# Eight-core two-layer transformer kernel: new order of the steps in both attention pipelines

## The diff under test

It reorders steps on all engines and splits some PSUM tiles; the arithmetic stays.

- Start: chunks 0 to 3 of the projection weights are done for each token group as soon as it is normalised (before: chunk 0 only); the second weight load is issued at the start. The convolution transposes are spread over other chunks.
- Weight sums: 40 beside the projections, 24 in the first attention.
- First attention: threshold sums, limits and the first ternary tiles are computed in its last iterations; ternary input tiles have 5 buffers instead of 3; the last two normalised tiles and weight tiles 4 to 7 move between the first feed-forward groups.
- Linear attention: normalisation and projection (n3, p) of the next group move to the end of the round before, under the gate; ps_lo has two buffers, n1 its own PSUM tiles (ps_n1); the update of a tile follows the statistics of the next; the n1 statistics are finished by twos instead of fours.
- Softmax attention of layer 1: the gate and the asc transposes come before the PV product; the normalised tile has its own PSUM tile ps_n2m, which shares its bank with the second half of ps_om; the first expert matmuls run in the last four iterations.

```diff
-    NSLOT, NSLOT1 = 3, 4
+    NSLOT, NSLOT1 = 5, 4
...
-    tw = [at("tw%d" % k, [128, 1024], F32, (WS + 12288, WS + 16384, REG1 + 16384)[k]) for k in range(NSLOT)]
+    tw = [at("tw%d" % k, [128, 1024], F32, (WS + 12288, WS + 16384, REG1 + 16384, ABS0, ABS0 + 4096)[k])
+          for k in range(NSLOT)]
...
             ps_o = ps(y, "ps_o", [128, 1024], F32)
-            ps_n2 = ps(y, "ps_n2", [128, 1024], BF16)
+            with ExitStack() as x:
+                ps_n2 = ps(x, "ps_n2", [128, 1024], BF16)
+            with ExitStack() as x:
+                ps_b0 = ps(x, "ps_b0", [128, 512], F32)
...
             ps_t = [ps(y, "ps_t%d" % k, [128, 1024], BF16) for k in range(2)]
+            ps_n1 = [ps(y, "ps_n1%d" % k, [128, 1024], BF16) for k in range(2)]
         with ExitStack() as y:
             ps_dh = [ps(y, "ps_dh%d" % k, [128, 512], F32) for k in range(2)]
-            ps_lo = ps(y, "ps_lo", [128, 1024], F32)
+        with ExitStack() as y:
+            ps_lo = [ps(y, "ps_lo%d" % k, [128, 1024], F32) for k in (1, 0)][::-1]
...
-        ps_om = ps(z, "ps_om", [128, 1024], F32)
         ps_ag = ps(z, "ps_ag", [128, 512], F32)
+        with ExitStack() as y:
+            ps_om = ps(y, "ps_om", [128, 1024], F32)
+        with ExitStack() as y:
+            ps_om0 = ps(y, "ps_om0", [128, 512], F32)
+            ps_n2m = ps(y, "ps_n2m", [128, 1024], BF16)
...
+    def qkv_count(n, tg):
+
+        return 4 * tg + n if n < 4 else 4 * n + tg
...
+    NQ = 40
...
+        return (k % 2, k // 2 + 1) if k < NQ else (k % 4, (k - NQ) // 4 + (NQ // 2 + 1 if k % 4 < 2 else 1))
...
             for i in range(4 * tg, 4 * tg + 4):
                 n_transposes(i)
             t.wait_ge(s_trev, 4 * tg + 4)
-            qkv_group(0, tg)
-        for n in range(1, 24):
+            for n in range(4):
+                qkv_group(n, tg)
+        for n in range(4, 24):
             for tg in range(4):
                 qkv_group(n, tg)
-                if n % 3 == 2:
-                    conv_transposes(n // 3, tg)
+                if n in conv_at:
+                    conv_transposes(conv_at[n], tg)
...
                 attend(i)
-        t.wait_ge(s_tau, 1)
...
+            if it == 14:
+                t.wait_ge(s_tau, 1)
+                t.wait_ge(s_e2, 12)
+                t.matmul(ps_b0[0:1, 0:1], sm[:, 9:10], ones_c[:], start=True, stop=True)
+                t.matmul(ps_b0[0:1, 1:2], sm[:, 10:11], ones_c[:], start=True, stop=True).then_inc(s_tpe, 1)
+            if it == 15:
+                t.wait_ge(s_tau, 2)
+                t.wait_ge(s_e2, 13)
+                t.matmul(ps_b0[:, 2:4], ones_f[:], tot_sb[0:1, 0:2], start=True, stop=True).then_inc(s_tpe, 1)
...
-        wt_transposes(0)
...
+        for j in range(4):
             wt_transposes(j)
...
+                if n == 0 and ic == 0:
+                    n2a_transposes(14)
+                elif n == 0:
+                    wt_transposes(3 + ic)
+                elif n == 1 and ic == 0:
+                    wt_transposes(7)
+                elif n == 1 and ic == 1:
+                    n2a_transposes(15)
...
         def n3_transposes(p):
             t.wait_ge(s_ap3, p + 1)
             if p % 4 < 2:
-                if p >= 4:
-                    t.wait_ge(s_e5, p - 1)
+                t.wait_ge(s_x3, p // 4 * 4)
...
             t.wait_ge(s_ap5, p + 1)
             if p % 4 < 2:
-                t.wait_ge(s_hu, min(p // 4 * 4 + 4, 15))
+                t.wait_ge(s_x3, p // 4 * 4 + 3)
...
-                ins = t.transpose(ps_t[p % 2][:, c * 128:(c + 1) * 128], tmd[p % 2][:, c * 128:(c + 1) * 128], idbf[:])
+                ins = t.transpose(ps_n1[p % 2][:, c * 128:(c + 1) * 128], tmd[p % 2][:, c * 128:(c + 1) * 128], idbf[:])
...
 
-        for s4 in range(5):
+        n3_transposes(0)
+        n3_transposes(1)
+        p_matmuls(0)
+        n3_transposes(2)
+        p_matmuls(1)
+        n3_transposes(3)
+        p_matmuls(2)
+        p_matmuls(3)
+        for s4 in range(4):
             k = 32 * (s4 - 1)
             p0 = 4 * s4
-            if s4 == 4:
-                for x in range(32):
-                    proj_unit(k + x)
-                break
-            n3_transposes(p0)
-            n3_transposes(p0 + 1)
-            for u in range(4):
-                p_matmuls(p0 + u)
-                if s4 > 0:
-                    proj_unit(k + u)
-                if u < 2:
-                    n3_transposes(p0 + u + 2)
+            if s4 > 0:
+                proj_unit(k)
+                proj_unit(k + 1)
...
             for u in range(4):
                 p = p0 + u
                 t.wait_ge(s_re, p + 1)
-                if p > 0:
-                    t.wait_ge(s_x3, p)
+                if u == 0:
+                    t.wait_ge(s_e5, p0)
+                elif u == 1:
+                    t.wait_ge(s_hu, min(p0 + 4, 15))
+                else:
+                    t.wait_ge(s_x3, p - 1)
                 for half in range(2):
                     for c in range(2):
-                        ins = t.matmul(ps_lo[:, half * 512:(half + 1) * 512], rfm[u][:, c * 128:(c + 1) * 128],
+                        ins = t.matmul(ps_lo[u % 2][:, half * 512:(half + 1) * 512], rfm[u][:, c * 128:(c + 1) * 128],
...
+
+
             n1_transposes(p0)
             n1_transposes(p0 + 1)
-            for u in range(4):
-                if s4 > 0:
-                    proj_unit(k + 28 + u)
-                if u >= 1:
-                    n1_gate(p0 + u - 1)
-                if u < 2:
-                    n1_transposes(p0 + u + 2)
+            if s4 > 0:
+                proj_unit(k + 26)
+            n1_gate(p0)
+            n1_transposes(p0 + 2)
+            n1_gate(p0 + 1)
+            if s4 > 0:
+                proj_unit(k + 27)
+            n1_transposes(p0 + 3)
+            if s4 < 3:
+                n3_transposes(p0 + 4)
+                n3_transposes(p0 + 5)
+            if s4 > 0:
+                proj_unit(k + 28)
+            n1_gate(p0 + 2)
+            if s4 < 3:
+                p_matmuls(p0 + 4)
+                n3_transposes(p0 + 6)
             n1_gate(p0 + 3)
+            if s4 > 0:
+                proj_unit(k + 29)
+            if s4 < 3:
+                p_matmuls(p0 + 5)
+                n3_transposes(p0 + 7)
+                p_matmuls(p0 + 6)
+            if s4 > 0:
+                proj_unit(k + 30)
+            if s4 < 3:
+                p_matmuls(p0 + 7)
+            if s4 > 0:
+                proj_unit(k + 31)
+        for x in range(32):
+            proj_unit(96 + x)
...
-                    t.wait_ge(s_e7, i - 3)
-                elif i >= 2:
-                    t.wait_ge(s_ate, i - 1)
+                t.wait_ge(s_ate, max(i - 1, 0))
...
         def o_proj(i, half):
             if half == 0:
                 t.wait_ge(s_ate, i + 1)
-                if i > 0:
-                    t.wait_ge(s_hs, i)
+                t.wait_ge(s_hs, i)
...
+            elif i >= 2:
+                t.wait_ge(s_e7, i - 1)
...
+        def moe_inner_part(n, ipr):
+            e, g_ = n // 4, n % 4
+            o = (e % 2) * 8192
+            k = 4 * n + ipr
+            if k % 16 == 0:
+                t.wait_ge(s_mw1[e % 2], 16 * (e // 2 + 1))
+            if k >= 2:
+                t.wait_ge(s_mg, k - 1)
+            for half in range(2):
+                ic = 2 * ipr + half
+                for cc in range(ND):
+                    ins = t.matmul(ps_i5[ipr % 2][:, half * 512:(half + 1) * 512],
+                                   w1b[:, o + cc * 1024 + ic * 128:o + cc * 1024 + (ic + 1) * 128],
+                                   act_fm[:, cc * T + g_ * 512:cc * T + (g_ + 1) * 512],
+                                   start=(cc == 0), stop=(cc == ND - 1))
+            ins.then_inc(s_mi, 1)
+
+        def moe_inner(n):
+            for ipr in range(4):
+                moe_inner_part(n, ipr)
...
+            i = it - 5
+            if 0 <= i < NT:
+                t.wait_ge(s_e7, i + 1)
+                t.wait_ge(s_nge, 16 + i)
+                t.wait_ge(s_asc, min(it - 1, NT))
+                gate_matmuls(16 + i, n2_tok(i), 1, ps_ag[:, 128:264])
+            i = it - 2
+            if 0 <= i < NT:
+                t.wait_ge(s_asc, i + 1)
+                t.wait_ge(s_pte, cgrp[min(it, NT)])
+                for e in range(8):
+                    ins = t.transpose(ps_T[:, e * 128:(e + 1) * 128], asc[i % 2][:, e * 128:(e + 1) * 128], idbf[:])
+                ins.then_inc(s_att, 1)
+            i = it - 1
             if 0 <= i < NT:
                 t.wait_ge(s_pte, cgrp[i + 1])
-                if i > 0:
-                    t.wait_ge(s_asc, i)
-                if i >= 5:
-                    t.wait_ge(s_nge, 16 + i - 4)
+                t.wait_ge(s_asc, i)
+                if i >= 4:
...
                 ins.then_inc(s_pv, 1)
-            i = it - 2
...
-            i = it - 5
...
-                t.wait_ge(s_asc, min(it, NT))
```

(196 more changed lines are left out.)

215 lines of the change are left out of this document (84 added, 131 removed).

## The program it belongs to

```python
x = L0_attn_x                                   # (8, 2048, 1024); each core has one batch row
# layer 0
x = x + LN(attn0(LN(x)))      # causal softmax attention; v passes a 3-tap convolution over tokens
x = x + LN(ffn0(LN(x)))       # 4096 wide; both weight matrices made ternary:
                              #   clip(round(w / mean(abs(w))), -1, 1)
# layer 1
x = x + LN(linattn1(LN(x)))   # linear attention with decay, over 16 tiles of 128 tokens
x = x + LN(moe1(LN(x)))
def moe1(x):
    n1 = LN(x); rw = gating(n1, 8 experts)      # cosine logits, softmax
    q, k, v = sum_e rw[e] * (n1 @ proj[e])      # 8 experts, 3 x 128 columns each
    hs = x + sum_e rw[e] * (softmax_causal(q k^T / sqrt(128)) v) @ o_proj[e]
    n2 = LN(hs); rw2 = gating(n2, 8 experts)
    return hs + sum_e rw2[e] * gelu(n2 @ w1[e]) @ w2[e]
```

## Where the time went without the edit

| | value |
|---|---|
| median of 3 runs | 2586.94 us (2585.63 to 2821.06) |
| the profiled execution | 2589.51 us; span of its slowest core 2587.0 us (cores 2569.9 to 2587.0) |
| PE busy | 2160.3 us (84%) |
| VectorE (DVE) busy | 1148.2 us (44%) |
| ScalarE (ACT) busy | 736.2 us (28%) |
| GpSimd (POOL) busy | 304.5 us (12%) |
| chain that ended last | PE 74%, DVE 10%, ACT 4%, issue 4%, DMA 3%, POOL 3% |
| feed-forward stage, 452 to 885 us | PE busy 432.23 of 433, clock 1.00 |
| one round of the linear attention, 1160 to 1270 us | PE busy 71.50 of 110, DVE 55.80, clock 0.79 |
| softmax attention of layer 1, 1428 to 1665 us | PE busy 141.98 of 237, DVE 114.43, ACT 97.51, clock 0.77 |
| expert part, 1665 to 2470 us | PE busy 801.61 of 805, clock 1.00 |
| matmuls in the chain at clock 1.00 | 24 of ps_h, 128x512, in 5.18 us |

### Its profile

How to read it: one execution, slowest core, us unless ns; L and a number is a source line. 1 busy time by engine, 2 the same in 40 slices (tenths; PEclk the granted TensorE clock), 3 DMA queues, 4 the chain that set the end, 5 groups by cost and what they waited for, 6 DMA issues and landing times.

```text
span 2587.0 us, 34071 instructions; the slowest of 8 cores (2569.9 to 2587.0 us)
## 1 busy us (share of the span) xinstructions
PE 2160.3 (84%) x11840; PEld 1079.2 (42%) x11840; DVE 1148.2 (44%) x1888; ACT 736.2 (28%) x1093; POOL 304.5 (12%) x636
## 2 busy tenths in 40 slices
PE   3998895999999953658578566699999999999996
PEld 2444453444444422434345233344444444444442
DVE  5443865566666683455454445311221221221245
ACT  3454763333233212221311344411111111111122
POOL 3100532000000333111110000100000000000023
PEclk8998997999999985778789678799999999999998
DMA  6655765222222734000000500123121121311024
GB/s 160 101 108 128 250 219 158 70 67 82 66 77 71 95 105 69 1 33 17 17 34 1 98 1 1 20 47 65 26 40 33 33 46 21 65 33 33 33 82 147
DMA packets 98597, 177.92 MB, mean 69 GB/s; under 512 B 31728, under 2 KB 46080, under 8 KB 98432
## 3 DMA queue, kind: packets, MB, share of 16 engines
q0 software_dynamic: 64512, 66.68, 15.4%
q1 hardware_dynamic: 33920, 109.06, 13.2%
HBM read 199.88 MB, written 25.17 MB: 87 GB/s over the span
## 4 chain that ended last, share of the span: by engine, by line
PE 74%; DVE 10%; ACT 4%; issue 4%; DMA 3%; POOL 3%; DVEq 0%; POOLq 0%; ACTq 0%; SPq 0%
PE ps_m L921 15%; PE ps_i5a L903 9%; PE ps_h L563 8%; PE ps_i5b L903 8%; PE ps_y L585 8%; PE ps_qkv L406 7%; PE ps_pj L610 7%; DVE bst L942 4%; PE ps_om L827 3%; PE ps_o L484 2%; PE ps_s L466 1%; ACT q_fm L1553 1%; PE ps_w L519 1%; ACT n1b L1488 1%; DMA bq_pp<-L_attn_b_qkv 1%
## 5 line engine op out<-in xcount | busy, mean ns | idle before, releaser
L1319 DVE SCALAR_TENSOR_TENSOR X<-ps_m,rw_tm,X 128x512 f32<-128x512 f32 x256 | 190.9, 750 | 663.9 <-PE ps_m L921 663.9
L921 PE MATMUL ps_m<-w2b,hm 128*128 128x512 bf16 x2048 | 447.6, 379 | 2.1 <-DVE X L1319 2.1
L921 PEld LDWEIGHTS ps_m<-w2b,hm 128*128 128x128 bf16 x2048 | 200.0, 98 | 244.6 <-issue 3.5
L585 PE MATMUL ps_y<-w2c,hf 128*128 128x512 bf16 x1024 | 231.1, 383 | 21.8 <-DVE X L1109 21.8
L903 PE MATMUL ps_i5a<-q_fm,w1b 128*128 128x512 bf16 x1024 | 238.1, 387 | 7.6 <-ACT hm L1571 7.6
L563 PE MATMUL ps_h<-q_fm,w1c 128*128 128x512 bf16 x1024 | 233.7, 381 | 0.0
L903 PE MATMUL ps_i5b<-q_fm,w1b 128*128 128x512 bf16 x1024 | 231.5, 379 | 0.0
L1571 ACT ACTIVATE hm<-ps_i5a 128x1024 bf16<-128x1024 f32 x64 | 65.6, 1024 | 541.1 <-PE ps_i5a L903 541.0
L1109 DVE TENSOR_TENSOR X<-X,ps_y 128x512 f32<-128x512 f32 x224 | 152.5, 686 | 126.7 <-PE ps_y L585 126.4
L610 PE MATMUL ps_pj<-wqkv,n1b 128*128 128x384 bf16 x1024 | 197.3, 347 | 4.8 <-DVE acc L1140 4.8
L406 PE MATMUL ps_qkv<-n_fm,wbuf 128*128 128x512 bf16 x768 | 178.4, 389 | 9.6 <-DVE n_fm L959 9.6
(11 more groups left out here) (303 smaller groups left out, 2301.6 us busy)
## 6 DMA issues: line engine op xcount, KB each, us to landing
wabs<-L_ffn_W SPq DMA_DIRECT2D x64, 512.0 KB, 6.5
tw<-L_ffn_W SPq DMA_DIRECT2D x64, 512.0 KB, 3.7
w1b<-L_ffn_w POOLq DMA_DIRECT2D x8, 2048.0 KB, 14.0
w2b<-L_ffn_w POOLq DMA_DIRECT2D x8, 2048.0 KB, 13.9
xs<-L_attn_x SPq DMA_DIRECT2D x8, 1024.0 KB, 9.6
xin<-L_attn_x POOLq DMA_DIRECT2D x16, 512.0 KB, 9.0
x_sc<-xin POOLq DMA_DIRECT2D x16, 512.0 KB, 6.5
xr<-x_sc SPq DMA_DIRECT2D x16, 512.0 KB, 3.9
```

Of the source, the lines that this page charges most:

```text
L585: ins = t.matmul(ps_y[k % 3][:], hf[n % 2][:, ic * 512 + u * 128:ic * 512 + (u + 1) * 128], w2c[c % 2][:, ic * 1024 + half * 512:ic * 1024 ...
L921: ins = t.matmul(ps_m5[k % 4][:], hm[n % 2][:, ic * 512 + u * 128:ic * 512 + (u + 1) * 128], w2b[:, o + ic * 1024 + half * 512:o + ic * 10 ...
L1319: v.scalar_tensor_tensor(dd, ps_m5[k % 4][:], rw2_tm[:, i * 8 + e:i * 8 + e + 1], dd, ALU.mult, ALU.add).then_inc(s_mev, 1)
```

## Expected

TensorE was taken to bound the two long stages, first feed-forward and expert, which stay untouched. Gains of 70, 45, 10, 10 and 15 sum to 150 us, less about 12: 2587 - 138 = 2449 us, range 2385 to 2515.

## On the chip

Faster: a run takes 4.9% less time than it did.

| | before | after |
|---|---|---|
| median | 2586.73 us (4 runs) | 2461.22 us (4 runs) |
| ratio, 95% interval | | 0.9513 (0.9492 to 0.9535) |
| the profiled execution | 2589.51 us, span 2587.0 | 2459.21 us, span 2457.5 (cores 2441.2 to 2457.5) |
| PE busy | 2160.3 us | 2120.1 us (86%) |
| DVE, ACT, POOL busy | 1148.2, 736.2, 304.5 us | 1145.1, 736.0, 308.5 us |

The changed kernel is 125.5 us faster. In some executions the cores of one die or both show a lower granted clock and take longer; one such execution of each kernel is in the two medians above (2821.1 and 2522.9 us; the other three are 2585.6 to 2586.9 and 2459.1 to 2463.2 us), while the ratio, the stages and all times of the experiments leave them out.

What follows compares the result with a forecast made beforehand.

Steps and rivals of the forecast that it cites:

- The linear stage: Linear attention: half of 143.5 us of TensorE waits for normalised tiles, gate tiles and ps_lo would go, 70 us gained.
- The ps_lo term: Linear attention: doubling ps_lo acts on 33.5 us of TensorE waits, counted at half within the 70 us.
- The softmax attention of layer 1: Softmax attention of layer 1: two thirds of 69.1 us of TensorE waits, for asc and ps_T, would go, 45 us gained.
- such new waits from the in-order VectorE: Linear attention: in-order VectorE returns part of the removed waits as new ones; no separate size given.
- The start: Kernel start: nine groups of eight matmuls, 1.73 us each, fill 31.3 us of waits for n0t, 10 us gained.
- the second weight load as a rival to the input x: Kernel start: the second weight load now competes with x; no separate size, the gain there counted as 10 us.
- The fear that weight sums would delay the projections: Projections: weight sums delay projection evictions, part of the strongest opposing case, giving 2600 us; chance of slower 0.02.
- The first attention: First attention: sixteen weight loads leave its first 63 us, thresholds and ternary tiles go under its last tiles; 10 and 15 us.
- The deduction of 12 us: Whole kernel: about 12 us taken off the 150 us sum, because several reordered waits may last as long elsewhere.

## Afterwards

### Why the prediction was right in the sum and wrong in the start

The prediction was 2449 us, in a range of 2385 to 2515, against 2461.2 measured: faster by over 2%, as forecast, with a gain of 125.5 us instead of 138.

**The main cause.** The new order of two stages carries 105 of the 125.5 us: with the linear-attention stage alone put back the kernel took 2512.1 us (51 more), and with the softmax attention of layer 1 alone put back 2515.3 us (54 more). In both, TensorE had waited for chains through VectorE, ScalarE and GpSimd while no engine was full. The first attention and its ternary tiles give 28 us more by the trace (34.2 there, less 6.3 for tiles moved into the feed-forward part), and the start takes 14 back: with the old start alone put back the kernel took 2447.2 us. That the total came within 12 us is in part luck: the start's miss and that of the linear stage are large, and an opposite one in the softmax stage makes up for some of them.

**The linear stage: mechanism right, size too high (70 forecast, 51 measured).** The step was that half of 143.5 us of TensorE's waits would go: those for the normalised tiles tmc and tmd, and for the single output tile ps_lo. They fell to 77.5 us, nearly by that half, but waits for VectorE's acc and ScalarE's n1b rose by about 23 us in their place. The ps_lo term, 17 us at half of 33.5, was over-counted: with a single buffer again 24 us of waits came back and only 7 to 12 us were lost, while the waits for tmd behind it fell by 12. The other 40 us or so of this stage, the early work on the next group and the statistics by twos, were not told apart.

**The softmax attention of layer 1: mechanism right, size too low (45 forecast, 54 measured, 59.6 by the trace).** The waits named, 40.3 us for asc (the attention output times the expert weights, which VectorE makes) and 28.8 for ps_T, did vanish, and two thirds of them were counted. What the sum left out is, above all, the clock: it counted waits only, at an unchanged length of matmuls. TensorE's granted clock was 0.77 in this stage, a mix of 1.2 and 2.4 GHz, and rose to 0.88, so the same matmuls were busy for 28.0 us less. With 98 idle matmuls laid into seven iterations of the old order the clock there went from 0.75 to 0.95, these iterations got 10.3 us shorter, and the stage 8.5 us shorter in the mean over the eight cores. The Trainium skill, "TensorE: Matmul & The Clock Gate", section "Part 1: The HAM clock gate", says that the default state is the throttled one and that activity releases it; these traces agree, with 0.75 and 0.95 for the same iterations without and with more activity. What worked against the gain is 30.1 us of waits at ps_T for VectorE, where there were 5.6: the forecast named such new waits from the in-order VectorE in its term for the linear stage, not in this one. Two of them, 18.5 us, stand behind its gate arithmetic.

The forecast also had no term for the first expert matmuls, which now run inside the last four iterations: behind the last score matmul the stage takes 73.8 us, against 85.0 before the change. With the gate and the normalised output put back, but not these matmuls, it is 76.0 us. So about 9 us of the stage fit their new place, which was not tried alone.

Within this stage the two parts that were tried add up rather than hide each other. By the mean length of the stage over the cores, the gate back behind PV costs 6.0 us, the normalised output back in ps_T 21.4 us, the two together 26.5 us, and the whole 55.0 us (on the slowest core 11.3, 22.2, 27.6 and 56.4). The prediction read the 40.3 us for asc as the place of the gate alone; with the gate put back and VectorE's statistics left behind asc, only 18.0 us of that wait returned. The other half fits the statistics, 1.5 us in each of 16 iterations, that stood ahead of asc. This half is argued from the rows, not tried. The gate must wait for asc at all because its products and PV share the tile ps_ag: the Trainium skill, "PSUM — Partial Sum Buffer", section "PSUM bank collisions raise a hardware error", asks that semaphores guard PSUM by bank (more exactly by bank and group of 32 partitions) and not by address. The waits in this kernel follow that; no run here tried without.

**The start: the step that failed (10 us of gain forecast, 14 us of loss measured).** The forecast was that 31.3 us of waits for n0t, the tiles that ScalarE normalises, get nine groups of matmuls to fill them. With the old start alone put back the kernel took 2447.2 us, 14 less than the changed one. The waits were not free room: the four chunks stand ahead of the next group's transposes in TensorE's queue, so the engines that normalise that group stop too, and the n0t waits came out as 35.2 us. The first distance between groups grew by 5.8 us, as much as the three further chunks take (3 x 8 x 216 ns = 5.2 us) and a little more, so filling gained nothing. What made a loss of it is mostly the weights. The forecast did name the second weight load as a rival to the input x, and the first group does start 3.2 us later (36.7 for 33.5 us). It overlooked the third, whose buffer is free only when the 16 early groups are done, and which is then waited for in full, 7.5 us. The fear that weight sums would delay the projections did not come true: with 40 of them and the old start the first score was at 244.4 us, against 243.9 with 24.

**The first attention: right (25 forecast, 28 by the trace).** The 29 us stretch of thresholds and ternary tiles, in which TensorE was busy 9 us, became 15 us in which it is busy 12.7. The forecast said that the change touches nothing in the feed-forward part; the tiles moved there cost it 6.3 us. What of the 34.2 us is due to fewer loads and what to the earlier tiles was not tried.

**The deduction of 12 us** for waits that last as long elsewhere was a step below the total, and by the trace these four terms came to 127.5 us where 150 were summed. But that is not waits lasting as long elsewhere alone: the start is 24 us below its forecast and the linear stage 16 below (54.0 by the trace), the softmax stage is 15 and the first attention 3 above. That the last two make up for the linear stage is luck: in the softmax stage it was mostly the clock, which the forecast did not count.

### What to carry to other kernels

Before filling a wait of an in-order engine with other work, look at what stands behind that work in the same queue: if it feeds the engine that is waited for, the wait only moves. A fill in smaller pieces, behind the work that feeds the others, may do better; that was not tried here.

In a stage where TensorE is idle a third of the time or more, count a removed wait together with the clock, since it may shorten the matmuls as well. Without that, a summed wait is worth well under its length, since part of it comes back at the next semaphore: in the linear stage 143.5 us of waits that the change acted on gave 51 us.

In an engine's queue, work that nobody waits for yet (here the statistics) belongs behind the instruction that another engine waits for. The rows fit this, 40.7 against 19.6 us of waits for asc, but it was not tried alone.

### What the runs showed of the hardware

That useless work can make a kernel faster: with 98 idle matmuls of 512 columns, some 21 us of TensorE time at full clock, the kernel took 2507.3 us instead of 2515.3 and its stage was 8.5 us shorter in the mean over the eight cores, as the granted clock of the stretch they stand in went from 0.75 to 0.95. TensorE's busy time there rose by only 8 us (63.1 to 71.1), so the real matmuls took less.

In the inner part of the feed-forward and expert stages (500 to 850 and 1750 to 2450 us before the change, 480 to 850 and 1650 to 2400 after it) all eight cores run matmuls nearly without a gap at a granted clock of 1.00; 24 of 512 columns took 5.18 us, 216 ns each. This is so in the profiled execution of either kernel.
